# Attention on one core: VectorE's additions placed in the value groups, maxima dealt anew over the chunks, and the first head's loads reordered

## The diff under test

Three things. The additions of the odd steps and the updates of the residual move to the steps at which PE starts a value group (12 and 25), two single additions excepted; PE's output products move with them. The maxima are dealt otherwise: 33 instead of 39 to the second chunk, 32 instead of 26 to the last, where they end at step 21, and the turn comes at step 22. At the start the high parts of the first head are loaded first and alone, with a semaphore of their own for the two fixed pieces; the rest is issued when they have landed, and PE waits for it only behind the first maxima.

```diff
-MAXES = {"short": (0, [0] * 13), "second": (0, [1, 2] * 13), "mid": (39, [1] * 26), "last": (143, [2] * 8 + [1] * 10 + [0] * 8)}
+EARLY = 7
+MAXES = {"short": (0, [0] * 13), "second": (0, [1, 1, 1, 2] * 6 + [1, 2]), "mid": (T + EARLY, [1] * 26),
+         "last": (5 * T + EARLY, [(j + 1) * 32 // 22 - j * 32 // 22 for j in range(22)] + [0] * 4)}
 SHORT_AT, WIDE_AT = {6: 0, 12: 7}, {12: 0, 25: 13}
-ODD_AT = {7: [3], 10: [5], 12: [7, 9, 11], 16: [13], 18: [15], 20: [17], 22: [19], 25: [21, 23, 25]}
+ODD_AT = {12: [3, 5, 7, 9, 11], 17: [13], 21: [15], 25: [17, 19, 21, 23, 25]}
-TURN = 19
+TURN = 22
...
             if kind == "second":
-                made = [(0, n) for n in range(T)] + [(CHUNKS - 1, n) for n in range(TAIL)]
+                made = [(0, n) for n in range(T)] + [(CHUNKS - 1, n) for n in range(EARLY)]
...
                 made = [(c - 1, n) for n in range(T)]
+                if kind == "last":
+                    made += [(CHUNKS - 1, n) for n in range(EARLY, TAIL)]
...
+            sp.dma_start(Khi[0][UP:QD, :].bitcast(F32), S["kr"][0]).then_inc(hi_fixed, 16)
+            sp.dma_start(Khi[0][QD:, :].bitcast(F32), S["edge"][0]).then_inc(hi_fixed, 16)
+            load_high(0, 0)                      # Khi<-kc, Qhi<-qc, Qhi<-qr, Qhi<-edge
+            sp.wait_ge(hi_loaded[0], 4 * 16)
+            load_low(0, 0)                       # Klo<-kc
             for b in range(2):
-                fix(Khi[b][UP:QD, :].bitcast(F32), S["kr"][0])
-                fix(Khi[b][QD:, :].bitcast(F32), S["edge"][0])
-                if b == 0:
-                    load(0, 0)
+                if b:
+                    fix(Khi[b][UP:QD, :].bitcast(F32), S["kr"][0])
+                    fix(Khi[b][QD:, :].bitcast(F32), S["edge"][0])
...
# VectorE
-                        if j == 8:
+                        if j == (8 if kind == "short" else 12):
                             add(*behind, 0)
-                        if j == 11 and kind != "second":
+                        if j == (11 if kind == "short" else 25) and kind != "second":
                             add(*behind, 1)
...
-                            if kind == "last" and n == T - 1:
+                            if kind == "last" and n == T + TAIL - EARLY - 1:
                                 top_end(h + 1)
...
# PE
-                        if j == 6:
+                        if j == (6 if kind == "short" else 10):
                             out(*behind, 0)
-                        if j == 10 and kind != "second":
+                        if j == (10 if kind == "short" else 20) and kind != "second":
                             out(*behind, 1)
...
-            pe.wait_ge(fixed, 16 * 11)
+            pe.wait_ge(hi_fixed, 16 * 2)
             pe.wait_ge(ones_set, 1)
             pe.wait_ge(hi_loaded[0], 4 * 16)
...
             top_turn(0)
+            pe.wait_ge(fixed, 16 * 9)
             pe.wait_ge(klo_loaded[0], 16)
```

More of the change, by code:

```diff
@@ L818, in attend @@
     v_loaded = [core.sem(f"at_v_loaded{b}") for b in range(2)]
+    hi_fixed = core.sem("at_hi_fixed")
     fixed = core.sem("at_fixed")
@@ L960, in fix, with load_high @@
                 sp.dma_start(to, source).then_inc(fixed, 16)
-            def load(h, b):
+            def load_high(h, b):
                 at = bass.ds(h * UP, UP)
@@ L968, in load, with load_low @@
                 sp.dma_start(Qhi[b][QD:, :].bitcast(F32), S["edge"][1]).then_inc(hi_loaded[b], 16)
-                sp.dma_start(Klo[b][0:UP, :].bitcast(F32), S["kc"][1, at, :]).then_inc(klo_loaded[b], 16)
+            def load_low(h, b):
+                sp.dma_start(Klo[b][0:UP, :].bitcast(F32), S["kc"][1, bass.ds(h * UP, UP), :]).then_inc(klo_loaded[b], 16)
             def load_rest(h, c):
@@ L1005, in turn_over @@
                 if isinstance(h, int):
-                    load(h + 1, 1 - b)
+                    load_high(h + 1, 1 - b)
+                    load_low(h + 1, 1 - b)
                     values(h + 1, 1 - b)
```

## The computation

```python
q = concat([q_c, rope(q_r)]);  k = concat([k_c, broadcast(rope(k_r))])    # 96 columns
attn = softmax(einsum('bhqd,bhkd->bhqk', q, k) / sqrt(96), axis=-1)
o = einsum('bhqk,bhkd->bhqd', attn, v)
x = o @ w_o + residual
```

## Baseline

| | |
|---|---|
| median of 3 runs | 4585.66 us (4581.21 to 4589.0) |
| the profiled execution | 4591.07 us, span 4589.4 us |
| PE / VectorE / ScalarE / GpSimd busy | 3759.8 / 2697.6 / 1718.6 / 1285.8 us |
| attention stage, first load issued to last score | about 857 to 3168 us |
| 1025 to 3175 us: PE / VectorE / ScalarE / GpSimd busy | 2075.4 / 1392.7 / 834.7 / 806.5 us |
| granted clock of PE, 1025 to 3175 us | 0.99 |

### One profiled run, no edit

One profiled execution on the slowest core, in us unless ns is written; L12 is line 12 of the kernel. 1 busy time (PEld: TensorE's weight loads), 2 busy tenths in 40 slices (PEclk: granted clock), 3 DMA queues, 4 the chain that ended last, 5 costly groups with the idle time before them and its releaser, 6 DMA issues. The chain is left out here.

```text
span 4589.4 us, 70755 instructions
## 1 busy us (share of the span) xinstructions
PE 3759.8 (82%) x20728; PEld 2789.0 (61%) x20728; DVE 2697.6 (59%) x4623; ACT 1718.6 (37%) x2751; POOL 1285.8 (28%) x1072
## 2 busy tenths in 40 slices
PE   4788647589999999999999999998499995994381
PEld 2777632146666656666666666665399993993371
DVE  4898646276766667666766667545433336444264
ACT  3777423103433333333333333344333332330250
POOL 0333100003333333333333333343033332002315
PEclk8999869759999999999999999998699997996696
DMA  2222116710010100101001010000211111542464
GB/s 84 104 104 104 60 50 251 176 35 4 5 39 5 39 6 4 41 3 39 6 11 34 5 39 5 4 0 0 79 55 55 55 55 71 186 163 89 136 202 119
DMA packets 166161, 289.45 MB, mean 63 GB/s; under 512 B 47156, under 2 KB 143782, under 8 KB 156915
## 3 DMA queue, kind: packets, MB, share of 16 engines
q1 hardware_dynamic: 155148, 256.98, 17.9%
q0 software_dynamic: 10864, 30.67, 2.1%
HBM read 214.88 MB, written 72.97 MB: 63 GB/s over the span
## 5 line engine op out<-in xcount | busy, mean ns | idle before, releaser
L1173 ACT ACTIVATE at_P<-at_S 128x512 f32<-128x512 f32 x1352 | 808.4, 598 | 1060.7 <-PE at_S L1220 931.9
L1063 DVE TENSOR_REDUCE at_part<-at_T 128x512 f32 (+1 forms) x1092 | 726.8, 685 | 535.0 <-PE at_T L1197 530.8
L1048 POOL TENSOR_TENSOR at_even<-at_even,at_P 128x512 f32<-128x512 f32 x568 | 740.5, 1304 | 799.2 <-ACT at_P L1173 783.6
L1235 PE MATMUL at_UR<-at_P,at_V 128*64 128x512 f32 x2496 | 603.3, 601 | 0.0
L1220 PE MATMUL at_S<-at_Qhi,at_Khi 98*128 (+1 forms) x1248 | 530.9, 425 | 1.4 <-ACT at_P L1173 1.4
L1197 PE MATMUL at_T<-at_Khi,at_Qhi 98*128 (+1 forms) x1092 | 441.1, 415 | 66.1 <-DVE at_part L1063 64.0
L1220 PE MATMUL at_S<-at_Qhi,at_Klo 98*128 (+1 forms) x1248 | 493.7, 396 | 0.0
L1220 PE MATMUL at_S<-at_Qlo,at_Khi 98*128 (+1 forms) x1248 | 493.4, 395 | 0.0
L1076 DVE TENSOR_TENSOR at_odd<-at_odd,at_P 128x512 f32<-128x512 f32 x560 | 448.3, 800 | 41.3 <-ACT at_P L1173 30.4
L1235 PEld LDWEIGHTS at_UR<-at_P,at_V 128*64 128x64 f32 x2496 | 184.6, 138 | 366.9 <-issue 343.6
L1045 POOL TENSOR_TENSOR at_even<-at_P 128x512 f32<-128x512 f32 x56 | 71.9, 1284 | 1046.3 <-ACT at_P L1173 921.2
(11 more groups left out here) (321 smaller groups left out, 7863.2 us busy)
## 6 DMA issues: line engine op xcount, KB each, us to landing
ga_adj<-in_adj_dram SPq DMA_DIRECT2D x26, 1664.0 KB, 6.7
ca_adj<-in_adjT_dram SPq DMA_DIRECT2D x26, 1664.0 KB
ed_rows<-combine SPq DMA_DIRECT2D x52, 512.0 KB, 3.7
es_w<-in_L_ffn_W_dram SPq DMA_DIRECT2D x64, 256.0 KB
qc<-lu_hilo SPq DMA_DIRECT2D x32, 416.0 KB, 3.1
kc<-lu_hilo SPq DMA_DIRECT2D x32, 416.0 KB, 3.2
slots_in<-rt_zero POOLq DMA_DIRECT2D x11, 768.0 KB, 14.0
es_x<-slots_in SPq DMA_DIRECT2D x32, 264.0 KB
```

What stands on the lines that cost most here:

```text
L1048: pool.tensor_tensor(even[:, :], even[:, :], Pr[slot_p(kind, j)][:, :], ALU.add).then_inc(even_sum, 1)
L1063: dve.tensor_reduce(part[:, at, n:n + 1].rearrange("p a t -> p (a t)"), Tp[slot][:, :], AX.X, ALU.max).then_inc(top_part, 1)
L1173: act.activation(Pr[slot_p(kind, j)][:, :], Sp[slot_s(kind, j)][:, :], ACT.Exp, scale=SCALE).then_inc(expd, 1)
L1235: done = pe.matmul(Up[half * UP:(half + 1) * UP, :], V[b][:, j, :], Pr[slot_p(kind, j)][:, :], start=(j < 2), stop=(j >= T - 2))
```

## On the chip

New time over old: 0.9849, so faster.

| | before | after |
|---|---|---|
| median | 4583.43 us (4571.29 to 4589.0) | 4512.66 us (4510.83 to 4513.77) |
| ratio, 95% interval | | 0.9849 (0.9828 to 0.9869) |
| span of the profiled execution | 4589.4 us | 4512.1 us |
| first maxima product starts | 894.35 us | 873.08 us |
| first to last exponential of attention | 2152.6 us | 2100.2 us |

The change makes the kernel 1.5% faster. Of the 77.3 us between the two profiled spans, 21.3 lie ahead of the first maxima product and 52.4 between the first and the last exponential. The medians are only 70.8 us apart, as the profiled execution before, at 4591.07 us, was longer than the four behind its median.

What follows compares the result with a forecast made beforehand. PE was taken to set the end in attention, waiting almost only for VectorE. Waits 50, clock 5 and start 21 us sum to 76 us less: predicted 4510 us, range 4475 to 4550.

Steps and rivals of the forecast that it cites:

- 50 of the 68 us of waits go: Attention stage: of PE's 68 us of waits for VectorE at the maxima products and the turns, 50 us would go.
- the 18 us that stay: Attention waits expected to remain: single additions at steps 17 and 21, join at step 2, last chunk's maxima, later turn.
- 5 us of clock back: Attention stage: a steadier PE regains part of its granted clock, estimated at 5 us from the 0.88 in the second chunk.
- 21 us at the start: Kernel start: high parts loaded first land near 872 us, so PE's wait until 894.35 us shortens by 21 us.
- Slower if five additions run past the value group: Additions hold back maxima and exponentials at both groups of 43 chunks, 2.5 us each: 4725 us; chance of slower 0.04.

## Review

### Why the prediction was right in its total, and wrong in two terms of it

The prediction said 4510 us; the kernel took 4512.66 us. The step at the start was right. Of the two terms for attention, the waits were forecast far too large and the clock far too small; together they gave 55 us where 52.4 were measured. That they made up for each other is luck.

**The main cause.** PE bounds attention, and before the change VectorE kept it waiting for maxima buffers, up to 1.9 us at a time. Behind such waits PE's granted clock fell to half for 3.4 to 10.2 us, 58.0 us in all in the attention stage (2.1 us at its very start left out). The change leaves 3.4 us of half clock. Products start 0.43 us apart at half clock and 0.23 at full, so 46% of that time is lost: 25 us of the 52.4 that attention gained. The waits themselves can be priced by when products start: the start, less the start of the product before, less the usual distance (0.23 us behind a product of 512 columns at full clock). By that they fell from about 95 to 65 us at the maxima products and grew by 3 us at the turns of the maxima: 27 us. The two make up the 52. The clock's share is that of one execution: another with the same attention code had 71.7 us of half clock, which would make it some 6 us more.

That the waits lower the clock was tried with nothing changed but a shorter reduction on VectorE in the second chunk. PE had the same instructions in the same order, half-clock time there fell from 47.8 to 3.4 us, and the kernel took 4554.92 instead of 4592.03 us. This settles it for the second chunks; not all half clock follows a wait for VectorE, as the last section shows.

**"50 of the 68 us of waits go": mis-sized.** It was counted in idle rows, and by these about 17 went (64.0 + 4.2 + 1.3 before, 36.8 + 7.4 + 7.8 after). The step that failed is the price of an addition. The prediction's only price for one was 0.7 us, and it named the single additions left at steps 17 and 21 as a part of the 18 us that stay; 64 of the 84 of them, over the seven heads that also make maxima, take over 1.3 us, up to 1.80, since GpSimd is adding at that time:

```profile
1350.07 1.29 POOL L1061 TENSOR_TENSOR at_even<-at_even,at_P 128x512 f32<-128x512 f32 x1 [0.53 <-ACT at_P L1186]
...
1350.11 1.80 DVE L1089 TENSOR_TENSOR at_odd<-at_odd,at_P 128x512 f32<-128x512 f32 x1
```

Behind each of these 64 PE waits for a maxima buffer, and these waits are 52 of the 65 us left at the maxima products. In the value groups (the runs of value products on PE) the change puts five additions in a row, and there all 420 take 0.67 to 0.69 us. So the change moved most additions to a good place, but 82 of all 616 still take over 1.3 us, where 89 did before; all of these overlap an addition of GpSimd by over half a microsecond, and none of those free of it takes over 0.69 us. With GpSimd's additions cut to 8 of 512 columns no addition is long, and the changed kernel takes 4456.59 us.

Which engine starts first decides who pays. In the trace of the changed kernel 100 pairs of additions overlap by over half a microsecond. VectorE's started behind GpSimd's in 87 of them, and it ended 0.55 us after GpSimd's in every one. In the other 13 VectorE's started first, by 0.1 us or less; there VectorE's takes its usual time and GpSimd's takes 1.76 us instead of 1.29:

```profile
1310.04 0.68 DVE L1089 TENSOR_TENSOR at_odd<-at_odd,at_P 128x512 f32<-128x512 f32 x1
...
1310.11 1.76 POOL L1061 TENSOR_TENSOR at_even<-at_even,at_P 128x512 f32<-128x512 f32 x1 [0.94 <-ACT at_P L1186]
```

The Trainium skill, in "SBUF — State Buffer", section "SBUF: two separate sides", says that a VectorE instruction with two SBUF inputs and a GpSimd instruction that reads SBUF lock each other out for the whole instruction. The trace agrees: 1.80 us beside GpSimd's 1.29, 0.71 without it; the maxima, which read PSUM, take 0.69 us with or without an addition of GpSimd beside them.

**"5 us of clock back": mis-sized the other way.** The granted clock of 0.88 over the 43 us from 1303 to 1346 us already said that 10 us of that one chunk ran at half clock. At 46% that is 4.7 us lost in that chunk alone, and the prediction gave 5 us for seven heads; the seven second chunks had 47.8 us of half clock, 22 us lost.

**"21 us at the start": right.** The first product starts 21.3 us earlier. With the new order of the loads alone the kernel's ratio was 0.9951, 22 us, so nothing of it was seen to be given back.

**Which part gave the rest.** The additions, updates and output products alone gave 44 us, the dealing of the maxima and the turn alone 23 us, the loads alone 22 us, each to within about 9 us; together 89, but the whole change gives 69 (0.0151 of 4592). The overlap is in the second chunks: with the additions alone they fell by 32.5 us over seven heads, with the maxima alone by 42.3, and with both by 54.6, which is 20.2 less than the sum. Either part alone takes their half-clock time away (47.8 to 0 us), and it can go only once. Of the 54.6 us 9.7 are moved products; the middle chunks fell by 12.8 us and the last ones rose by 13.2.

**"Slower if five additions run past the value group": did not come.** Five additions take 3.6 us, and VectorE is idle behind them for 2.1 to 3.0 us before the next maximum. (The 215 us of this case counted 43 wide chunks with maxima; there are 42.)

### What to carry to other kernels

When PE waits for another engine, the wait can cost more than its idle row: look for stretches of half clock right behind it, and price them by how far apart the products start. Breaking up the longest waits can be worth as much as shortening their sum. Price an addition of two SBUF tiles on VectorE by what GpSimd does at that moment, and put it where GpSimd is idle. The long additions that are left at steps 17 and 21 are the next thing to move here; no run tried where.

### What the runs showed of the hardware

- In the kernel before, all 7 of PE's waits for a maxima buffer that cost 1.70 to 1.94 us by the start of the next product had half clock begin within 0.4 us; of 28 that cost 1.65 us 3 were followed by it. In the run with the loads alone, whose attention code is the same, it was 6 of 7 and 5 of 28: such a wait makes half clock likely, not certain. In the changed kernel 65 waits cost 0.5 to 1.3 us each, and none was followed by it.
- Short waits hardly show as idle time: a 512-column product is recorded as 0.39 us but the next one starts 0.23 us after it, so an idle row leaves out about 0.16 us of each wait. By idle rows PE's waiting at the maxima products fell from 65.3 to 44.6 us, by starts from about 95 to 65.
- Half clock also comes where PE goes on to the next turn of the loop over the heads and waits for nothing that the profile shows: in the run with the additions alone 13.7 us of half clock, 6 us lost, began at the end of such a gap of 1.7 us in a short chunk, and 3.4 us in the changed kernel. One profile of a variant can be some microseconds longer by that alone; the short chunks of that run took 113.3 us against 103.9 before, with no part of the change in them. In the same run, and in that with the shorter reduction, 3.4 us of half clock began where no product in the 3 us before had come more than 0.4 us late; why stays open.
- When an addition on VectorE and one on GpSimd, both with two SBUF inputs, meet, the one that starts second is stretched: VectorE's from 0.69 to as much as 1.80 us, GpSimd's from 1.3 to about 1.8. VectorE's reductions from PSUM are not (0.69 us either way).
